# Non-local attention on two images: the projection of image 1 placed inside the attention groups of image 0

**Profile.** The page is one execution under the profiler, slowest core; times in us unless marked ns, Lnnn a source line. Parts: engine busy times, 40 slices in busy tenths (PEclk is TensorE's granted clock), DMA queues, the critical chain, the costliest instruction groups (busy, mean ns, idle before and its releaser), DMA issues. The chain is left out here.

```text
span 3395.8 us, 93977 instructions
## 1 busy us (share of the span) xinstructions
PE 3237.7 (95%) x35392; PEld 2009.2 (59%) x35392; DVE 2271.1 (67%) x2934; ACT 1730.7 (51%) x2998; POOL 2219.6 (65%) x2442
## 2 busy tenths in 40 slices
PE   7999999999999889999999999968997998999999
PEld 4566666666666546666666666635555986444444
DVE  6888788888786578887888887737886445222222
ACT  7455555555555755555555555535665430333333
POOL 6699999999999669999999999974554000000000
PEclk9999999999999999999999999989998998999999
DMA  2000000000000100000000000012221672011010
GB/s 74 1 8 12 6 6 12 6 6 12 6 6 14 39 34 8 6 12 6 6 12 6 6 12 6 8 45 76 76 81 57 171 209 78 25 37 37 25 37 19
DMA packets 71864, 110.97 MB, mean 33 GB/s; under 512 B 6592, under 2 KB 41920, under 8 KB 71744
## 3 DMA queue, kind: packets, MB, share of 16 engines
q1 hardware_dynamic: 66272, 100.26, 9.9%
q10 hardware_dynamic: 5472, 9.13, 0.8%
HBM read 75.81 MB, written 25.17 MB: 30 GB/s over the span
## 5 line engine op out<-in xcount | busy, mean ns | idle before, releaser
L444 POOL TENSOR_TENSOR p_low<-probs 128x384 bf16<-128x384 f32 x2048 | 1865.5, 934 | 198.8 <-ACT probs L354 115.9
L354 ACT ACTIVATE probs<-sT 128x512 f32<-128x512 f32 x2048 | 1111.9, 595 | 900.4 <-PE sT L209 899.6
L501 DVE TENSOR_REDUCE chunk_max<-s_max 128x1 f32<-128x1024 f32 x960 | 1174.7, 1224 | 376.6 <-PE s_max L199 370.6
L222 PE MATMUL acc<-g_sb,probs 128*128 128x129 bf16 x8192 | 862.2, 221 | 5.0 <-POOL p_low L444 4.4
L224 PE MATMUL acc<-g_sb,p_low 128*128 128x65 bf16 x8192 | 832.9, 193 | 0.0
L222 PEld LDWEIGHTS acc<-g_sb,probs 128*128 128x128 bf16 x8192 | 738.4, 97 | 132.2 <-POOL p_low L444 13.3
L224 PEld LDWEIGHTS acc<-g_sb,p_low 128*128 128x128 bf16 x8192 | 729.0, 98 | 120.3 <-issue 0.6
L208 PE MATMUL sT<-q,kh 128*128 (+1 forms) x2048 | 779.6, 381 | 0.0
L209 PE MATMUL sT<-q,kl 128*128 (+1 forms) x2048 | 778.1, 380 | 0.0
L199 PE MATMUL s_max<-kh,q 128*128 128x512 bf16 x1920 | 575.8, 382 | 7.1 <-DVE chunk_max L501 6.9
L507 DVE TENSOR_TENSOR p_low<-probs 128x256 bf16<-128x256 f32 x1024 | 527.0, 515 | 61.9 <-ACT probs L354 61.7
(11 more groups left out here) (112 smaller groups left out, 2813.3 us busy)
## 6 DMA issues: line engine op xcount, KB each, us to landing
band<-in_taps SPq DMA_DIRECT2D x128, 225.0 KB
x_ring<-in_x SPq DMA_DIRECT2D x16, 512.0 KB, 3.7
x_res<-in_x SPq DMA_DIRECT2D x32, 256.0 KB, 2.8
x_scratch<-y SPq DMA_DIRECT2D x32, 256.0 KB, 2.2
inputs<-x_scratch SPq DMA_DIRECT2D x16, 512.0 KB, 3.7
v_sb<-window_vt SPq DMA_DIRECT2D x256, 32.0 KB
o_scratch<-window_o_sb ACTq DMA_DIRECT2D x16, 512.0 KB, 3.1
osum<-o_scratch SPq DMA_DIRECT2D x4, 2048.0 KB, 15.5
```

Source lines behind the costliest of these rows:

```text
L222: nc.tensor.matmul(out, p_high[:, u % 4, cols], g_sb[:, 2 * u + k, :], start=u == 0 and k == 0 and t % 2 == 0, stop=False, skip_group_chec ...
L354: nc.scalar.activation(probs[:, u % 4, k * GROUP:(k + 1) * GROUP], sT[:, SCORE_BANK[j]], ACT.Exp).then_inc(exped, 1)
L444: last = nc.gpsimd.tensor_tensor(p_low[:, u % 4, cols], probs[:, u % 4, cols], p_high[:, u % 4, cols], ALU.subtract)
L501: nc.vector.tensor_reduce(chunk_max[:, p:p + 1], s_max[:].rearrange("p h n -> p (h n)"), X, ALU.max).then_inc(pair_free, 1)
```

**Starting point.**

- time of the profiled execution: 3397.61 us
- span of its profile: 3395.8 us
- mean granted TensorE clock: 0.979
- busy: PE, DVE, ACT, POOL: 95%, 67%, 51%, 65% of the span
- image 0: projection, then attention: 0 to 98 us, 98 to 1131 us
- image 1: projection, then attention: 1137 to 1225 us, 1225 to 2256 us

**Task.**

```python
def _L0_conv_ref(inp, w_theta, b_theta, w_phi, b_phi, w_g, b_g, w_out, b_out):
    B, C, H, W = (2, 256, 64, 64)
    CH = C // 2
    theta = conv1x1(inp, w_theta, b_theta)
    phi = conv1x1(inp, w_phi, b_phi)
    g = conv1x1(inp, w_g, b_g)
    L = CH * H
    th = theta.reshape(B, L, W)
    ph = jnp.swapaxes(phi.reshape(B, L, W), 1, 2)
    gg = g.reshape(B, L, W)
    attn = jax.nn.softmax(jnp.matmul(th, ph), axis=-1)
    o = jnp.matmul(attn, gg).reshape(B, CH, H, W)
    return conv1x1(o, w_out, b_out) + inp
x = _L0_conv_ref(x, ...)
x = _L1_conv_ref(64, 64, x, ...)
```

**Change tried.** The projection step `n` of image 1 (two query/key matmul pairs, bias, nine ScalarE writes, four GpSimd subtractions, one value projection of 256 pixels) is issued inside group `n` of image 0; group 14 holds two steps, group 15 none. Keys, low keys and values get a second set of buffers; the queries of image 1 go over the places that image 0 has finished with, `APART` = 2 groups behind. The first group of image 1 gets its maxima from ordinary `pair`s in groups 14 and 15 of image 0 in place of `first_max`. All groups of both images are written out on the four compute engines (the loop over images and that over groups go). The second set's constant rows are set on GpSimd between the end of image 0's projection and its first group.

```diff
+APART = 2
+LOOP = (1, GROUPS - 2)
...
-        q1 = sb("q1", [P, LK], BF16)
-        q2 = sb("q2", [P, LK], BF16)
-        kh = sb("kh", [P, LK], BF16)
-        kl = sb("kl", [P, LK], BF16)
-        g_sb = sb("g_sb", [P, H, VX], BF16)
+        q1 = sb("q1", [P, LK + APART * GROUP], BF16)
+        q2 = sb("q2", [P, LK + APART * GROUP], BF16)
+        kh = [sb("kh0", [P, LK], BF16), sb("kh1", [P, LK], BF16)]
+        kl = [sb("kl0", [P, LK], BF16), sb("kl1", [P, LK], BF16)]
+        g_sb = [sb("g_sb0", [P, H, VX], BF16), sb("g_sb1", [P, H, VX], BF16)]
...
+        def queries(b, g):
+            return g + APART if b == 0 else g
+        def steps_in(b, g):
+            if b:
+                return []
+            if isinstance(g, int):
+                return {GROUPS - 2: [GROUPS - 2, GROUPS - 1], GROUPS - 1: []}.get(g, [g])
+            return [g]
...
         @block.tensor
+            def project_beside(n):
+                if slot_beside(n):
+                    pe.wait_ge(last_landed, 16)
+                else:
+                    pe.wait_ge(beside_landed, 16 * (n + 1))
+                for pair_row in range(2):
+                    at = pair_row * 2 * W
+                    for kt in range(KT):
+                        last = nc.tensor.matmul(misc[:, pair_row * 2 * CH:(pair_row + 1) * 2 * CH],
+                                                x_beside(n)[:, kt, at:at + 2 * W], wqk_sb[:, kt],
+                                                start=kt == 0, stop=kt == KT - 1)
+                last.then_inc(beside_projected, 1)
+            def values_beside(n):
+                pe.wait_ge(beside_biased, n + 1)
+                for kt in range(KT):
+                    last = nc.tensor.matmul(misc[:, 0:4 * W], wg_sb[:, kt], x_beside(n)[:, kt], start=kt == 0,
+                                            stop=kt == KT - 1)
+                last.then_inc(beside_values, 1)
...
             def group(b, g, first, following):
+                steps = steps_in(b, g)
                 for u in range(UNITS):
                     p = u + LEAD
                     if p < PAIRS_G and following >= 1:
-                        pair(b, g + 1, p)
+                        pair(*next_group(b, g, 1), p)
                     elif p >= PAIRS_G and following >= 2:
-                        pair(b, g + 2, p - PAIRS_G)
+                        pair(*next_group(b, g, 2), p - PAIRS_G)
...
+                    for i, n in enumerate(steps):
+                        if u == 12 + 8 * i:
+                            pe.wait_ge(y_ready, b * GROUPS + g + 1)
+                            if i:
+                                pe.wait_ge(beside_g_ready, n)
+                            project_beside(n)
+                        if u == 15 + 8 * i:
+                            values_beside(n)
...
+            group(0, 0, True, 2)
+            for g in range(*LOOP):
+                group(0, g, False, 2)
+            group(0, GROUPS - 2, False, 2)
+            group(0, GROUPS - 1, False, 2)
+            for g in range(GROUPS - 2):
+                group(1, g, False, 2)
+            group(1, GROUPS - 2, False, 1)
+            group(1, GROUPS - 1, False, 0)
+            project_out(1, GROUPS - 1)
...
         @block.scalar
+                    for i, m in enumerate(steps):
+                        if u == 15 + 8 * i:
+                            act.wait_ge(beside_biased, m + 1)
+                        if u == 16 + 8 * i:
+                            values_high(m)
+                        elif 15 + 8 * i <= u < 20 + 8 * i:
+                            for last in itertools.islice(work[i], 3 if u in (15 + 8 * i, 17 + 8 * i) else 2):
+                                pass
...
         @block.gpsimd
+            def split_beside(n, i, units):
+                pool.wait_ge(low_ready_p, units)
+                if i == 0:
+                    pool.wait_ge(beside_high, n + 1)
+                low_part(1, n, slot_beside(n), i // 2, i % 2).then_inc(beside_low, 1)
+                pool.wait_ge(beside_low, 4 * n + i + 1)
+                if i == 3:
+                    pool.sem_inc(beside_split, 1)
...
+                    for i, m in enumerate(steps):
+                        if u in range(20 + 8 * i, 28 + 4 * i, 2 - i):
+                            split_beside(m, (u - 20 - 8 * i) // (2 - i), (b * GROUPS + g) * UNITS + u + 3)
...
         @block.vector
+                    for i, m in enumerate(steps):
+                        if u == 13 + 8 * i:
+                            bias_beside(m)
+                        if u == 17 + 8 * i:
+                            low_beside(m)
```

More of the change, by code:

```diff
@@ L150, in nonlocal_part, with slot_beside, x_beside, next_group @@
         y_stored = sem("y_stored")
+        beside_landed = sem("beside_landed")
+        last_landed = sem("last_landed")
+        beside_projected = sem("beside_projected")
+        beside_biased = sem("beside_biased")
+        beside_high = sem("beside_high")
+        beside_low = sem("beside_low")
+        beside_split = sem("beside_split")
+        beside_values = sem("beside_values")
+        beside_g_high = sem("beside_g_high")
+        beside_g_ready = sem("beside_g_ready")
         LOADS = 5
         def step_rows(t, n, r, lo):
-            return t[lo:lo + HALF, 4 * n * CH:4 * (n + 1) * CH].rearrange("p (h r o) -> p r h o", h=2, r=2)[:, r]
+            return t[lo:lo + HALF, bass.ts(n, 4 * CH)].rearrange("p (h r o) -> p r h o", h=2, r=2)[:, r]
+        def queries(b, g):
[6 more added lines that the diff above has]
+            return [g]
+        def slot_beside(n):
+            return 1 if isinstance(n, int) and n == STEPS - 1 else 0
+        def x_beside(n):
+            return x_ring[:, slot_beside(n), :, 0:4 * W]
+        def next_group(b, g, more):
+            if isinstance(g, int) and g + more >= GROUPS:
+                return b + 1, g + more - GROUPS
+            return b, g + more
         block = ctx.enter_context(nc.Block())
@@ L169, in _, with load_beside @@
[L169 to L189, removed]
+            def load_beside(n, landed):
+                sp.dma_start(x_beside(n), x[1].rearrange("(k p) n -> p k n", p=P)[
+                    :, :, bass.ts(n, 4 * W)]).then_inc(landed, 16)
@@ new lines, in group @@
+            def group(b, g):
+                n = b * GROUPS + g
+                sp.wait_ge(y_ready, n + 1)
+                sp.dma_start(x_res[:], x[b].rearrange("(k p) n -> p k n", p=P)[
+                    :, :, bass.ts(g, QT * W)]).then_inc(res_landed, 16)
+                if b == 0 and not (isinstance(g, int) and g >= GROUPS - 2):
+                    sp.wait_ge(beside_values, g + 1)
+                    load_beside(g + 1, beside_landed)
+                sp.wait_ge(y_ready, n + 2)
+                sp.dma_start(x1[b].rearrange("(k p) n -> p k n", p=P)[:, :, bass.ts(g, QT * W)],
+                             y[:]).then_inc(y_stored, 16)
@@ new lines, in _ @@
+            load(0)
+            with sp.Fori(1, CHUNKS // 2) as i:
+                load(i)
+            sp.wait_ge(g_projected, CHUNKS + 1)
+            load_beside(0, beside_landed)
+            sp.wait_ge(g_projected, CHUNKS + 2)
+            load_beside(STEPS - 1, last_landed)
+            with sp.Fori(0, GROUPS - 2) as g:
+                group(0, g)
+            group(0, GROUPS - 2)
+            group(0, GROUPS - 1)
+            for dst, src in constants:
+                sp.dma_start(dst, src).then_inc(constants_landed, 16)
@@ L190, in _ @@
+            sp.wait_ge(y_stored, 16 * (GROUPS + 1))
+            for k in range(2):
+                sp.dma_start(inputs[:, k], x1[0].rearrange("(k p) n -> p k n", p=P)[
+                    :, :, bass.ts(k, CHUNK)]).then_inc(inputs_landed[k], 16)
+            with sp.Fori(0, GROUPS) as g:
+                group(1, g)
             sp.wait_ge(y_stored, 16 * (B * GROUPS + 1))
@@ L196, in pair @@
                 t, c = p // 8, 2 * (p % 8)
-                pe.wait_ge(pair_free, (b * (GROUPS - 1) + g - 1) * PAIRS_G + p + 1)
+                if b and isinstance(g, int) and g == 0 and p < 8:
+                    pe.wait_ge(beside_split, c + 2)
+                pe.wait_ge(pair_free, (b * GROUPS + g - 1) * PAIRS_G + p + 1)
                 for half in range(2):
-                    last = nc.tensor.matmul(s_max[:, half], q1[:, bass.ds(g * GROUP + t * P, P)],
-                                            kh[:, (c + half) * 512:(c + half + 1) * 512], start=True, stop=True)
+                    last = nc.tensor.matmul(s_max[:, half], q1[:, bass.ds(queries(b, g) * GROUP + t * P, P)],
+                                            kh[b][:, (c + half) * 512:(c + half + 1) * 512], start=True, stop=True)
                 last.then_inc(pair_scored, 1)
@@ L258, in group @@
                         pe.wait_ge(y_ready, b * GROUPS + g + 1)
-                        shift_rows(b, g + 1)
+                        if steps:
+                            pe.wait_ge(beside_g_ready, steps[-1] + 1)
```

(197 more changed lines are left out.)

135 lines of the change are left out of this document (31 added, 104 removed).

**Outcome.** About level: a run takes 0.38% more time than it did.

| | before | after |
|---|---|---|
| median | 3398.17 us (3396.34 to 3401.21, 5 runs) | 3411.72 us (3404.79 to 3417.44, 5 runs) |
| ratio | | 1.0038, 95% interval 1.0022 to 1.0054 |
| span of the profiled execution | 3395.8 us | 3407.9 us |
| busy PE, DVE, ACT, POOL | 95%, 67%, 51%, 65% | 94%, 74%, 51%, 61% |
| mean granted TensorE clock | 0.979 | 0.983 |

The two profiled spans differ by 12.1 us, the medians by 13.6. The projection stage between the images is gone, as it was meant to be, and yet nothing is left of it.

What follows compares the result with a forecast made beforehand. TensorE was taken to bound the groups: 82.5 us from the boundary less 44 us of projection gave 38 net, less 5 for waits and start, so 3401 - 33 = 3368 us, 8 in 10 between 3352 and 3388.

Steps and rivals of the forecast that it cites:

- The boundary is worth 82.5 us: Between the first groups of images 0 and 1: 1125.41 us would become 16 full groups, 1042.9 us, saving 82.5 us.
- The projection on TensorE costs 2.75 us a group, 44 us in all: In image 0's groups: each inserted projection step adds 2.75 us of TensorE matmuls, 44 us over sixteen.
- GpSimd and ScalarE have room for the bunched work; 5 us for that and for the start: In image 0's groups: inserted work fits on average; some 5 us lost to short waits, including doubled constants at the start.
- Written-out groups should cost what looped ones do: In the attention groups of both images: writing out the loops was taken to add no time.
- The rival given for slower: GpSimd has no real slack; its 64 subtractions, 43 us, go onto TensorE's path: 3406 us; slower was given 0.05.

**Why the prediction of 3368 us was wrong.**

The forecast was 3368 us, with 3352 to 3388 as the range, taken from 3401 us before; the kernel before has since measured 3398.17 us, so the forecast is faster by 30 to 33. The changed kernel measured 3411.72 us, slower by 13.6 (ratio 1.0038, interval 1.0022 to 1.0054). The main cause is a step that the prediction took for granted: writing the groups out on ScalarE, which costs 39.6 us here. A group of attention is 32 units; in each, ScalarE exponentiates the scores and VectorE and GpSimd subtract the high parts from the result, side by side. The terms, one by one:

**"The boundary is worth 82.5 us": right.** Image 1's first group ended 1125.4 us after image 0's first, where sixteen full groups of 65.17 us are 1042.7; that leaves 82.7, or 82.5 with the prediction's 65.18. With ScalarE's loops put back the changed kernel was 25.0 us faster than before (3397.17 to 3372.14 us). Of the 82.5 us the projection took 43 and the start 6.6, which leaves 33. Of the other 8, 6.5 went to the four groups up to image 1's first that were still written out on ScalarE and 0.7 to the rest of image 1 (an attribution by the group times, not a run of its own).

**"The projection on TensorE costs 2.75 us a group, 44 us in all": right.** With ScalarE looped the groups of image 0 with a projection step took 67.83 us, 2.66 over the 65.17 before (2.71 over that run's own 65.12 without a step), 43 us in sixteen.

**"GpSimd and ScalarE have room for the bunched work; 5 us for that and for the start": too small, though not by much.** With ScalarE looped the short waits inside the groups were nearly nothing: TensorE's matmuls waited 1.1 us for VectorE in all of 160 to 1100 us. The start alone cost 6.6 us: the first weighing matmul came at 105.2 us and not at 98.6, since TensorE waits for the second set's constant rows, which GpSimd sets before the first group (from one profile to another this start moves by 1 to 2 us). GpSimd's three memsets there took 3.51, 6.92 and 0.39 us, and the long one fills a single row of 8192 bf16. The changed kernel's timeline of PE at that point, waiting for the last of them:

```profile
93.73 0.61 PE L291 MATMUL misc<-ident_bf,neg_max 128*128 128x128 bf16 x4 [6.89 <-POOL g_sb L544]
```

**"Written-out groups should cost what looped ones do": this step failed, and it is the main cause of the outcome.** With ScalarE alone looped again, all else of the change kept, the kernel took 3372.14 us; the written-out program of ScalarE costs the other 39.6 us. The group times agree: 13 x 1.81 = 23.5 us in image 0's looped groups and 15.8 us in image 1. With ScalarE alone written out in the kernel before, that kernel went from 3397.17 to 3440.46 us, and no work had moved. Writing out GpSimd alone left it at 3400.43 us (ratio 1.0004). The two subtractions hinder each other, and their order in a unit hung on a few hundredths of a microsecond. VectorE's subtraction took 0.41 us where it started 0.02 us ahead of GpSimd's second one, and 1.05 us where it started 0.06 us behind it. ScalarE with constant waits starts an exponential 0.41 us after the score matmul, with register waits 0.49 us (before the change and after, in every group). With the earlier exponential GpSimd starts earlier and gets in first (the slow order). VectorE's mean goes from 478 to 873 ns and its busy share from 81% to 96%, and it then bounds the group of image 1 at 66.36 us, where TensorE bounded it at 65.17. In image 0, where VectorE also has the projection's bias to add, a group lost 69.64 - 67.83 = 1.8 us.

**The rival given for slower, "every one of GpSimd's inserted subtractions goes onto TensorE's path, 3406 us", came near the time for the wrong reason.** GpSimd was less busy than before (81% against 92% in image 1), and image 1, which has no inserted subtraction, lost 16.5 us.

The sum of the parts by the ends of the groups: +10.4 us up to the end of the first group (6.6 of the start, the rest the first step and the blocked VectorE), -14.4 us over the sixteen groups that follow, +16.5 us in the rest of image 1, 12.5 us in all beside the 12.1 us between the spans.

What was shown is that ScalarE's program with constant waits, alone, brings the slow order about in the looped groups, and with register waits takes it away there, in both kernels. Outside the loops the order isn't decided by these waits alone: in the kernel before, whose waits all go by registers, the first group of image 0 ran in the slow order (VectorE's subtraction 913 ns) and the first of image 1 in the fast one (454 ns). A slower supply of the longer program isn't what ScalarE's written-out form cost, for its exponentials start sooner after their matmuls and not later. That the 0.08 us are the whole of the way from there to GpSimd's earlier start is read from the timelines; there GpSimd starts by that much sooner against VectorE's reduction (0.78 us from the exponentials to the reduction before, 0.87 after), but no run shifted the exponentials by other means.

**What to carry to other kernels.**

Where VectorE and GpSimd both read SBUF with two-input operations in the same unit, look up in the timeline which of them starts first and by how little; here 0.08 us decided the order of whole loops, and an engine that got faster elsewhere tipped it. Compare the mean duration of one unchanged instruction between the two profiles before explaining idle time: here 478 against 873 ns showed at once which engine had lost time, though not yet which one had caused it. And when a change both moves work and unrolls loops, put the loops back one engine at a time, since each engine's program is its own; keeping ScalarE's loops here gives 3372.14 us.

**What the runs showed of the hardware that was not expected.**

- With the wait on ScalarE's own instruction, by a constant, the exponential started 0.08 us sooner than with the wait on a register instruction in front of it (0.41 against 0.49 us after the releasing matmul's start).
- A VectorE subtraction of 128 x 256 f32 took 0.41 us unhindered and up to 1.10 us behind a GpSimd subtraction of 0.83 us; the GpSimd one behind VectorE's took up to 1.10 us. A group mixes both orders, in a pattern that repeated over the thirteen looped groups of an image: VectorE's mean stayed at 478 ns before and, in image 1, at 874 ns after. In the changed kernel the first subtraction after the shift write near 1479 us came in the fast order (0.45 us at 1481.00), and the next one was slow again.
- Removing instructions made the kernel slower: with ScalarE's program written out, and its register instructions gone, the kernel before took 43 us more.
- Instruction DMA of the changed kernel grew from 1.20 to 3.31 MB on its queue; with ScalarE looped, and TensorE's, VectorE's and GpSimd's groups still written out, the looped groups of image 1 ran at 65.12 us against 65.17 before, so these three engines' written-out code cost nothing.
